# Rotary attention over 32 rounds: SyncE's order within a round, and TensorE's order within a quarter

### What is the reference?

```python
def _L1_xattn_ref(x, ctx, pos_map, ctx_pos_map, Wq, Wkv, Wout, bout):
    ...
    q = (x @ Wq).reshape(b, n, N_HEADS, HEAD_DIM)
    k, v = jnp.split(ctx @ Wkv, 2, axis=-1)
    k = k.reshape(b, ctx_n, N_HEADS, HEAD_DIM)
    v = v.reshape(b, ctx_n, N_HEADS, HEAD_DIM)
    q = apply_axial_rope(q, pos_map)
    k = apply_axial_rope(k, ctx_pos_map)
    scale = 1.0 / np.sqrt(HEAD_DIM).astype(np.float32)
    logits = jnp.einsum('bqhd,bkhd->bhqk', q, k) * scale
    w = jax.nn.softmax(logits, axis=-1)
    attn = jnp.einsum('bhqk,bkhd->bqhd', w, v)
    attn = attn.reshape(b, n, N_HEADS * HEAD_DIM)
    return attn @ Wout + bout
```

### What does the change do?

Four things. SyncE's round loads one half of the next slot, stores the shift rows, loads the other half, handles both transfers of the reciprocals, and only then sends the shift rows on. VectorE transposes the shift rows after two of the four maxima of a group's first quarter instead of after all four, and takes the reciprocals one quarter earlier. TensorE's quarter becomes both score pairs, two maxima, the values, two maxima. The values take the third place of five in the PSUM ring instead of the fourth, and the waits follow.

```diff
-    def load(self, sp, scr, g, s):
-
-        for half in range(2):
+    def load(self, sp, scr, g, s, halves=(0, 1)):
+
+        for half in halves:
...
-            return ring_ps[(QUARTER * c + (0, 1, 2, 4)[h]) % 4]
+            return ring_ps[(QUARTER * c + (0, 1, 3, 4)[h]) % 4]
...
-            return ring_ps[(QUARTER * (c + 1) + 3) % 4]
+            return ring_ps[(QUARTER * (c + 1) + 2) % 4]
...
-                    early.load(sp, scr, g + RING - 1, (g + RING - 1) % RING)
-                if g >= 4 and g % 2 == 0:
-                    fetch_rinv((g - 4) // 2)
+                    early.load(sp, scr, g + RING - 1, (g + RING - 1) % RING, (0,))
                 if g + 1 < GROUPS:
                     sp.wait_ge(shift_turned, g + 1)
                     early.store_shift(sp, g + 1)
+                if g + RING - 1 < GROUPS:
+                    early.load(sp, scr, g + RING - 1, (g + RING - 1) % RING, (1,))
+                if g >= 4 and g % 2 == 0:
+                    fetch_rinv((g - 4) // 2)
+                if g >= 3 and g % 2:
+                    store_rinv((g - 3) // 2)
+                if g + 1 < GROUPS:
                     early.send_shift(sp, g + 1, (g + 1) % RING)
                 if g:
                     store_out(g - 1)
                 if g >= 2 and g % 2 == 0:
                     fetch_pair((g - 2) // 2)
-                if g >= 3 and g % 2:
-                    store_rinv((g - 3) // 2)
...
-                    if h < 2:
-                        wait_count(pe, max_read, (c - 1) * GROUP + h + 2)
+                    if h == 0:
+                        wait_count(pe, max_read, (c - 1) * GROUP + 2)
+                    elif h == 1:
+                        wait_count(pe, part_copied, c - 1)
                     elif h == 2:
-                        wait_count(pe, part_copied, c - 1)
+                        wait_count(pe, max_read, c * GROUP)
                     else:
                         pe.wait_ge(max_read, c * GROUP + 1)
...
-                pe.wait_ge(max_read, GROUP * min(c + 1, (GROUPS - AHEAD) * KT))
+                pe.wait_ge(max_read, min(GROUP * c + 3, GROUP * (GROUPS - AHEAD) * KT))
...
-                pe.wait_ge(part_copied, (GROUPS - 1) * KT + t + 1)
+                pe.wait_ge(part_copied, (GROUPS - 1) * KT + (2, 3, 4, 1)[t])
...
                     scores(g, k, 0)
+                    scores(g, k, 1)
                     maxima(g + AHEAD, k, 0, 1)
-                    scores(g, k, 1)
-                    maxima(g + AHEAD, k, 2)
                     if k:
                         values(g, k - 1)
                     elif g:
                         values(g - 1, KT - 1)
-                    maxima(g + AHEAD, k, 3)
+                    maxima(g + AHEAD, k, 2, 3)
...
-            def read_maxima(g, q):
-                for h in range(GROUP):
+            def read_maxima(g, q, heads=range(GROUP)):
+                for h in heads:
...
-                        read_maxima(g + AHEAD, q)
+                        read_maxima(g + AHEAD, q, (0, 1) if q == 0 else range(GROUP))
                     if q == 0 and g + 1 < GROUPS:
                         turn_shift(g + 1)
-                    if q == 2 and g >= 3 and g % 2:
+                    if q == 0 and g + AHEAD < GROUPS:
+                        read_maxima(g + AHEAD, q, (2, 3))
+                    if q == 1 and g >= 3 and g % 2:
                         reciprocals((g - 3) // 2)
```

### What did one profiled run look like?

One profiled execution on the slowest core, in us unless ns is written; L12 is line 12 of the kernel. 1 busy time (PEld: TensorE's weight loads), 2 busy tenths in 40 slices (PEclk: granted clock), 3 DMA queues, 4 the chain that ended last, 5 costly groups with the idle time before them and its releaser, 6 DMA issues. The chain is left out here.

```text
span 1707.8 us, 24995 instructions
## 1 busy us (share of the span) xinstructions
PE 1563.8 (92%) x8240; PEld 1149.5 (67%) x8240; DVE 1054.1 (62%) x1916; ACT 790.5 (46%) x1264; POOL 603.7 (35%) x570
## 2 busy tenths in 40 slices
PE   6988699999959889888888889899999999999998
PEld 5777589999947653333233346668888888888886
DVE  5887722222239988888788856655555557545456
ACT  5654223233234529888788863443333333223232
POOL 1120113323237754554544343233233322333332
PEclk8999799999989979999899999999999999999999
DMA  8995326563255775555555421543324335422221
GB/s 276 340 364 199 111 92 248 197 247 109 74 182 184 240 184 143 125 119 116 121 114 112 110 77 66 181 140 118 132 82 133 121 154 224 167 78 78 76 69 50
DMA packets 127899, 254.20 MB, mean 149 GB/s; under 512 B 49232, under 2 KB 63184, under 8 KB 119072
## 3 DMA queue, kind: packets, MB, share of 16 engines
q1 hardware_dynamic: 121536, 232.16, 42.9%
q0 software_dynamic: 6240, 20.45, 3.6%
HBM read 284.02 MB, written 102.63 MB: 226 GB/s over the span
## 5 line engine op out<-in xcount | busy, mean ns | idle before, releaser
L1356 DVE TENSOR_REDUCE early_top<-r_ring 128x1 f32<-128x512 f32 x480 | 292.0, 675 | 49.8 <-PE r_ring L1365 49.6
L2121 ACT ACTIVATE r_probs<-r_st 128x1024 f32<-128x1024 f32 x256 | 249.3, 1030 | 44.1 <-PE r_st L2049 43.1
L48 PE MATMUL f_bank<-late_xnT,late_weights 128*128 128x512 f32 x1056 | 252.4, 391 | 0.0
L48 PEld LDWEIGHTS f_bank<-late_xnT,late_weights 128*128 128x128 f32 x1056 | 196.7, 188 | 41.0 <-issue 0.7
L2891 DVE TENSOR_TENSOR attn_rows<-attn_rows,f_bank 128x512 f32<-128x512 f32 x132 | 90.8, 688 | 195.0 <-PE f_bank L48 130.3
L48 PE MATMUL m_bank<-w_place,m_xT 128*128 x936 | 168.4, 329 | 3.0 <-DVE m_xT L1247 3.0
L2049 PE MATMUL r_st<-early_slots 50*128 50x512 f32 x384 | 131.8, 476 | 35.3 <-DMA early_slots<-shift_rows 33.8
L2885 ACT ACTIVATE attn_rows<-f_bank 128x512 f32<-128x512 f32 x132 | 79.0, 598 | 179.9 <-PE f_bank L56 125.8
L48 PEld LDWEIGHTS m_bank<-w_place,m_xT 128*128 128x128 f32 x936 | 153.6, 190 | 6.8 <-issue 3.6
L1962 POOL TENSOR_TENSOR r_outT<-r_outT,r_parts 128x512 f32<-128x512 f32 x96 | 123.7, 1288 | 91.4 <-ACT r_parts L2117 90.8
L3096 POOL TENSOR_TENSOR wout_split<-attn_rows,wout_split 128x512 fp32r<-128x512 f32 x66 | 85.7, 1299 | 186.5 <-ACT wout_split L3072 186.5
(11 more groups left out here) (343 smaller groups left out, 2841.8 us busy)
## 6 DMA issues: line engine op xcount, KB each, us to landing
w_place<-expert_split SPq DMA_DIRECT2D x72, 1408.0 KB
w_place<-expert_split SPq DMA_DIRECT2D x36, 1024.0 KB
late_w_dram<-late_weights SPq DMA_DIRECT2D x11, 1920.0 KB, 6.3
expert_split<-w_place SPq DMA_DIRECT2D x10, 1408.0 KB, 9.0
w_place<-expert_split SPq DMA_DIRECT2D x36, 384.0 KB
late_weights<-late_w_dram SPq DMA_DIRECT2D x11, 1024.0 KB, 5.0
late_weights<-late_w_dram SPq DMA_DIRECT2D x11, 896.0 KB, 4.8
early_slots<-y_rows SPq DMA_DIRECT2D x16, 512.0 KB, 7.8
```

Source lines behind the costliest of these rows:

```text
L48: last = nc.tensor.matmul(out, l, r, start=(i == 0), stop=(i == len(passes) - 1))
L1356: return nc.vector.tensor_reduce(self.top[g % 2][:, q, h:h + 1], bank[:], AXIS_X, ALU.max, negate=True)
L2121: nc.scalar.activation(probs[k][:, 2 * pair:2 * pair + 2, :], st_ps[pair][:], ACT.Exp, scale=SCALE).then_inc(exp_done, 1)
```

### How fast was the old version?

| | |
|---|---|
| Median of three executions | 1711.93 us (1710.31 to 1714.41) |
| The profiled execution | 1709.58 us, span 1707.8 us |
| Busy, share of the span | PE 92%, DVE 62%, ACT 46%, POOL 35% |
| DVE L1356, reduce of one maxima bank | x480, 292.0 us busy, 49.8 us idle before |
| ACT L2121, exponentials of one pair of heads | x256, 249.3 us busy, 44.1 us idle before |
| PEld L1365, weight loads of the maxima | x352, 62.2 us busy, 108.2 us idle before |

### Did it help?

Change in run time: -1.6%.

The changed kernel takes 1682.39 us (median of four executions, 1680.77 to 1684.88), the kernel before, on the same chip, 1711.12 us (median of four too). The ratio is 0.9836, with a 95% interval of 0.9808 to 0.9864: 28.7 us less.

What follows compares the result with a forecast made beforehand. VectorE's reductions bound the inside of groups, and shift rows sent late by SyncE the gaps between them. 30 groups x 1.3 us = 39 us, less 2 us, leaves about 37 us gain: 1675 us, range 1662 to 1697 us.

Steps and rivals of the forecast that it cites:

- the gaps between groups are what can be won: Between groups, VectorE starved 49.6 us in 31 waits for late shift rows; 39 us of it was to come back.
- TensorE's new quarter is worth nothing: TensorE's reordered quarter priced at nothing: VectorE still sets 2.4 us, and the sum of TensorE's work is the same.
- the denser stretch: 2 us taken off the 39 us gain for the denser stretch, leaving about 37 us.
- VectorE's four reductions set a quarter's 2.4 us: Inside a group, VectorE's four reductions were to set each quarter's 2.4 us, also with TensorE's new order.
- two delays were summed as if each paid by itself: Store about 1.9 us earlier in SyncE's round, transpose 1.2 us earlier on VectorE: 3 us of chain saved in a group.
- 30 groups alike: Each of 30 groups, with a mean gap of 1.6 us, was to give back 1.3 us: 39 us.
- half the bytes ahead make the store land sooner: SyncE's store of shift rows sat behind 768 KB of loads; with half the bytes ahead, part of 3 us saved.
- The way to the other side: Late second half of keys and queries, plus ScalarE's copy, costs 0.4 us more per group: 1724 us; slower had chance 0.06.

### Why was the prediction right, and where a step of it failed?

The forecast was 1675 us (1662 to 1697 us), faster; measured were 1682.39 us, 28.7 us less than before, where 37 us less had been forecast. The mechanism it named, shift rows that leave SyncE too late, was the right one. Its sum came near partly by luck, as two of its terms missed in opposite directions.

**The main cause.** Every second group of the attention waited for its shift rows (the maxima of its queries, which go through memory), because they left late: SyncE issued eight loads ahead of their store, and VectorE made their transpose after four reductions. The change shortens both delays. The store follows the transpose after 0.74 us instead of 1.49 us, and the transpose comes two reductions of 0.60 us sooner; by this estimate the store goes out 1.95 us earlier. The period of these slow groups, the time from one group to the next, fell from 13.30 to 11.33 us, by 1.97 us, which is 27.6 us in 14 of them; the other groups stay at 9.6 us. The whole gain comes from SyncE's order together with the earlier transpose: with these two and VectorE's earlier reciprocals, and TensorE's old quarter, the kernel ran at 0.9835 of the time before (0.9794 to 0.9876), with the whole change at 0.9836.

**Right: the gaps between groups are what can be won.** The prediction said that VectorE starved 49.6 us there and that the change gives back 39 us of it. VectorE's idle time before its reductions fell from 49.8 to 22.2 us, by 27.6 us.

**Right: TensorE's new quarter is worth nothing.** The prediction priced it at nothing and then took 2 us off the gain for the denser stretch. Alone it gave 0.9989 (0.9969 to 1.0009), and leaving it out of the whole change cost nothing that could be seen: 0.9835 against 0.9836, where a difference of some 0.4% would be lost. The reason given, that VectorE's four reductions set a quarter's 2.4 us, is only in part shown. VectorE reduces at 0.60 us a bank in either order, but in a stretch of the kernel before without a gap (690 to 699 us) all three engines are full: VectorE is busy for 9.00 us, TensorE for 8.89 us and ScalarE for 8.87 us of 9.00 us.

**Incomplete: two delays were summed as if each paid by itself.** They lie one behind the other across two engines. With SyncE's new round alone the kernel took 1708.08 us against 1707.72 us: SyncE then waited 55.7 us for the transpose and 26.8 us for reciprocals. TensorE's waits for shift rows fell by 8.7 us in the slow rounds but rose by 7.7 us in the others, where the send now stands behind four loads and the 256 KB fetch of the reciprocals. The prediction had foreseen that these delay the send's landing, and had let it cost a part of each group's gain; without the earlier transpose it costs nearly all. With the earlier transpose and reciprocals alone it took 1707.0 us: the transpose lay ready 1.9 to 2.7 us until SyncE came to it, and SyncE waited 113.4 us for its own stores to land. With SyncE's round and the reciprocals a quarter earlier, but the transpose late, the ratio was 0.9964 (0.9936 to 0.9992), so the reciprocals are the small part and the transpose the large one.

**Missed: 30 groups alike.** The prediction read one slow group, with a gap of 3.25 us, and spread the lost time over all 30 groups, 1.3 us back in each, 39 us. The time was lost in every second group alone, and those gave back 1.97 us each: 14 x 1.97 = 27.6 us. Half as many groups gained, each half as much again, and so the sum came near.

**Failed: half the bytes ahead make the store land sooner.** The prediction put the chain 3 us shorter, partly since the store would stand behind 384 KB of loads instead of 768 KB. From the store of the shift rows to their sending on, the slow rounds took 5.16 us before and 5.21 us after, and in both kernels SyncE waited there for the landing after a fetch. What came earlier was only the store itself, by the 1.95 us above, and not the 3 us.

**What held the store instead.** A 256 KB fetch of finished output rows stands just ahead of the loads in exactly these rounds, and the prediction left it out. The landing times of the 128 KB loads behind it are 4.2 and 4.5 us (issues from 802 to 805.1 us after the change), against 2.6 and 2.8 us in the round without it (811 to 813.5 us):

```profile
early_slots<-k_split SPq DMA_DIRECT2D x1, 128.0 KB, 4.2
early_slots<-q_split SPq DMA_DIRECT2D x1, 128.0 KB, 4.5
```

```profile
r_kM<-k_split SPq DMA_DIRECT2D x1, 128.0 KB, 2.6
r_qS<-q_split SPq DMA_DIRECT2D x1, 128.0 KB, 2.8
```

With that fetch issued behind the send, and nothing else changed, the time from store to send fell to 3.63 us, VectorE's idle time to 9.5 us and the kernel to 1671.87 us. Its ratio to the kernel before is 0.9785 (0.9747 to 0.9823). So the fetch, and not the number of loads, set the landing in these rounds.

**The way to the other side did not come.** The prediction's strongest rival let the second half of keys and queries land too late for the next group's maxima. In the waits after the change TensorE stood for such a load once, for 0.2 us; its longest wait in the scores is 2.0 us, for the shift rows.

### What carries over to other kernels?

When a value passes from one engine to another through a queue in program order, find for each hand-over who waited for whom, on both sides: if the receiver was late, an earlier sender gains nothing, and the other way round, so try both together before either is given up. If only every second round is slow, compare the two kinds of round stage by stage; what stands in one and not in the other (here one fetch) is the suspect, rather than what both have. Before a store is moved ahead of another engine's wait, look at which waits of the same queue it passes or gathers: here a store of reciprocals put ahead of the send brought 26.8 us of waiting with it in the kernel with SyncE's new order alone, and 14.1 us were left in the changed kernel, although the reciprocals are made a quarter earlier there.

### What did the runs show of the hardware that was not expected?

One fetch of 256 KB, 128 rows of 2 KB led by eight heads in memory, slows what is queued behind it by more than its size suggests. In two neighbouring rounds, loads of 64 and 128 KB landed in 4.2 to 5.2 us behind it and in 2.6 to 2.8 us without it, 1.6 to 2.6 us later; at the 189 GB/s of the loads below, 256 KB would take 1.4 us, by an estimate. The slow landings move with the fetch. These are the loads of the queries, 128 KB each, over the whole stretch; `r_qS` is a slot that only even rounds fill, and two of three loads named `early_slots` belong to odd rounds. First the changed kernel, then the one with the fetch moved behind the send, where it stands ahead of the even rounds' loads:

```profile
early_slots<-q_split SPq DMA_DIRECT2D x42, 128.0 KB, 4.2
r_qS<-q_split SPq DMA_DIRECT2D x16, 128.0 KB, 2.8
```

```profile
early_slots<-q_split SPq DMA_DIRECT2D x42, 128.0 KB, 2.8
r_qS<-q_split SPq DMA_DIRECT2D x16, 128.0 KB, 4.8
```

When it was moved, the 256 KB store of the output stood right behind it in every second round: its median landing over all rounds rose from 2.7 us (changed kernel) to 3.8 us, with 6.2 us in one such round. The stretches of the changed kernel show how it moves (columns: us; busy of PE, PEld, DVE, ACT, POOL; TensorE's clock; DMA share; GB/s); the first is one in which the fetch had been issued and the loads behind it hardly begun, the last one of loads behind a store of the output:

```profile
803.20:804.00 0.80, 0.80 (x8) 0.55 (x4) 0.80 (x3) 0.80 (x3) 0.80 (x2) 1.00 0.42 69
...
791.00:793.50 2.50, 2.29 (x18) 0.92 (x18) 1.23 (x3) 1.75 (x2) 2.42 (x4) 1.00 0.61 189
```

In the first stretch the DMA engines are busy for 0.42 of the time and move 69 GB/s, 164 GB/s for a full share; in the last 189 GB/s at 0.61, 310 GB/s for a full share. If the first stretch is the fetch alone, it uses less than half of the engines' time and is only half as fast in it.

The Trainium skill, "DMA: Bandwidth & Descriptors", section "Why a DMA increments its semaphore by 16 and not by 1", says that a transfer is spread over the largest number of engines up to 16 that divides the slowest dimension of both its sides. For this fetch, eight heads by 16 rows at the source, that would be eight engines. The share of 0.42 agrees with it, but the trace names no engines, so it stays an explanation that was not shown; a fetch led by 16 was not tried.

That page also has it, in the section "Queues, rings and completion order", that each DMA engine consumes its descriptors in ring order. The slow landings right behind the fetch, and the 3.63 us from store to send once it is gone from there, agree.

What stays open: why the fetch moves at half the rate within its share, and whether the 256 KB fetch of the reciprocals, which stands in the other rounds, slows what follows it in the same way. With SyncE's new order alone the send right behind that one took 3.3 to 3.9 us to the scores instead of about 2 us, but four loads stood there too.
